# Maxima taken ahead of weight pieces, a second buffer for the probabilities' low part, and a later third score bank in an eight-core two-layer attention kernel

## The chip, the cores and the metric

The kernel runs on all eight cores of one Trainium2 chip. Each core does its own share and no core waits for another. The metric is the device time in microseconds of the slowest core. Engines are named as the profile names them: PE (TensorE), DVE (VectorE), ACT (ScalarE), POOL (GpSimd), SP (SyncE, which only issues DMAs).

## The reference, cut to what matters

```
x  = L0_attn_x                                   # 4 x 256 x 512
xn = layernorm(x)
s  = attention(xn; wq, wk, wv, wo)               # 32 heads of 16, rotary, causal softmax
g  = silu(expert_ffn(xn; gate, 8 experts))       # one expert for each token, by the largest gate
x  = x + s * g
xn = layernorm(x)
s  = gqa_attention(xn; w_qkv, w_dense)           # 32 query heads, 8 key/value heads, rotary, causal
g  = silu(lora_ffn(xn; router, A, B))            # the best two of 4 low-rank experts
out = x + s * g
```

## The kernel before, in words

A core has one batch element (256 tokens, as two tiles of 128) and computes the output of one of its two tiles. Layer 0 is done for both tiles, layer 1 for the core's own tile.

**Precision.** Each fp32 matrix is carried as two f16 matrices, a high and a low part. For weights, ACT writes the high part (L510) and then DVE the low part (L701), piece by piece. A piece is 512 KB, staged in one of six slots; there are 32 pieces. SP issues the DMA of piece i once the low part of piece i-6 is done (L409). `until[name]` is the number of pieces up to a named weight, `split_by` the list of counts by which the layer-0 loop splits pieces, `split(n)` does all pieces up to n.

**Layer-0 attention** goes through eight groups of four heads (k = 0 to 7), software-pipelined. For group k:

- `turn_qk` (PE, L1154 and L1172) turns queries and keys into one PSUM bank; ACT takes the queries out (`turned`, L613), DVE the keys (`k_turned`, L979 and L980).
- `scores` (PE, L1195 to L1207) makes the scores with queries on partitions, in three banks' worth, alternating between the two banks of psS. Bank u may be written only when the maximum of bank u-2 is taken. DVE's `maxima` reduces each bank (L993) and writes the negated maxima into the queries' rows, so that a second product comes out shifted.
- `turn_q` (PE) turns the queries with their maxima, which waits for all three maxima of the group; ACT takes them out (`with_maxima`, L618).
- `scores_t` (PE, L1222 to L1237) makes the scores again with keys on partitions, in three banks of psBW.
- `softmax` (ACT) makes the exponentials twice: as f16 (L629, the high part) and as fp32 into p32 (L637). POOL subtracts one from the other (`low_parts`, L478) into p_lo. In layer 0 there is one p_lo buffer, so POOL waits until the values of the group before have been read.
- `values` (PE, L1264 to L1268) multiplies probabilities by values into psO, DVE divides (`outputs`, L1003 and L1011). For each pair of groups PE turns the result into psW (`turn_chunk`, L1283), ACT and DVE split it (`chunk_hi` L643, `chunk_lo` L1026). psW is also the bank of the expert products.

Beside the attention each iteration does one unit of the expert layer: twelve 128x512 products on PE (`unit_product`, L1141) and one scaled addition on DVE (`job(0, "expert", k)`, L921), and splits two weight pieces.

Every engine's queue is written out by hand, in order. Iteration k of `run0` is, before the change:

- PE: turn_q(k); turn_chunk (k = 3, 5, 7); scores(k+1) banks 0 and 1; turn_qk(k+2); scores(k+1) bank 2; scores_t(k); expert k; values(k-1).
- DVE: three maxima(k+1); chunk_lo (k = 3, 5, 7); one piece; k_turned(k+2); expert k; outputs(k-1); (k = 7: low_rest, DVE's half of the last low part, L1019); one piece.
- ACT: with_maxima(k); chunk_hi; one piece; turned(k+2); softmax(k); one piece.
- POOL: low_parts(k), whenever it may.

Ahead of the loop stands `lead`: `sel` and two `gather` steps for the expert layer, `chosen` (transposes on PE, two evictions on ACT, L573 and L574) and the last weight piece of expert 0. After it come unit 8 (into psT), the values of group 7, `split_y` (L580 and L870), the output projection (`out0`, L1121) and `y` (L1420 and L1423).

## Time and profile before

| what | value |
|---|---|
| median of 3 timed runs | 210.88 us (209.94 to 213.71) |
| profiled execution, its own time | 211.76 us |
| its span on the slowest core, core 6 | 209.9 us |
| spans of the eight cores | 191.8 to 209.9 us |
| busy, core 6 | PE 161.6, DVE 139.7, ACT 104.7, POOL 58.1 us |
| chain that ended last | PE 47%, DVE 29%, issue 9%, DMA 5%, ACT 4% |

Times in the profile count from the start of a core's span. "Busy" counts instructions that compute. A wait is written "engine line waited <- engine line that released it". PEclk is the granted TensorE clock as a share of 2.4 GHz.

### The profile page before, as it was taken

What the parts mean: (1) busy time and instruction counts of PE and PEld (TensorE: products, weight loads), DVE (VectorE), ACT (ScalarE), POOL (GpSimd) and SP (SyncE); (2) the same over time, 40 slices, a digit from 0 to 9 for tenths busy, and PEclk for the clock granted to TensorE, in tenths of its full rate; (3) what the DMA queues carried; (4) which work ended last, traced back from release to release, by engine and by line L of the source; (5) the groups of instructions that cost most, each with busy time, mean ns of one, the idle gap of its engine ahead of it and who ended that gap; (6) DMA issues with size and microseconds to landing.
All of it is one profiled execution on the core that took longest, in us unless ns stands there. A gap on an engine that the chain in (4) does not pass through costs nothing.

```text
span 209.9 us, 3389 instructions; the slowest of 8 cores (191.8 to 209.9 us)
## 1 busy us (share of the span) xinstructions
PE 161.6 (77%) x1273; PEld 90.0 (43%) x1273; DVE 139.7 (67%) x256; ACT 104.7 (50%) x147; POOL 58.1 (28%) x56
## 2 busy tenths in 40 slices
PE   4998798569497595949959297798949977877681
PEld 1544245345255353525536155353226744654340
DVE  4567954755956859496594937496796488556943
ACT  2359573545455083733527256536142476877410
POOL 7402222100505023050320505060110221877700
PEclk9998888856758687675767658888886889998566
DMA  4984996023050441404234050431000000000001
GB/s 153 208 284 139 257 243 220 5 97 103 8 187 5 81 122 61 139 3 126 73 52 151 0 196 9 136 70 48 0 0 0 0 3 0 3 0 3 2 0 50
DMA packets 5199, 16.99 MB, mean 81 GB/s; under 512 B 576, under 2 KB 832, under 8 KB 5184
## 3 DMA queue, kind: packets, MB, share of 16 engines
q1 hardware_dynamic: 5184, 16.78, 27.7%
q8 instruction: 10, 0.16, 0.3%
q14 instruction: 5, 0.04, 0.1%
HBM read 16.52 MB, written 0.26 MB: 80 GB/s over the span
## 4 chain that ended last, share of the span: by engine, by line
PE 47%; DVE 29%; issue 9%; DMA 5%; ACT 4%; POOL 2%; SPq 1%; DVEq 1%; POOLq 0%
PE psBW L1141 14%; DVE w_all L701 13%; PE psS L1121 6%; DMA slots<-in_w_qkv 5%; PE psBW L1121 3%; DVE ffn L921 3%; PE psBW L1225 3%; PE psO L1121 3%; DVE qs L993 2%; PE psS L1207 2%; PE psBW L1237 2%; PE psBW L1233 2%; PE psS L1205 2%; PE psBW L1222 1%; DVE attn L1011 1%
## 5 line engine op out<-in xcount | busy, mean ns | idle before, releaser
L478 POOL TENSOR_TENSOR p_lo<-p,p_his 128x1536 f16<-128x1536 f32 (+2 forms) x11 | 29.7, 2699 | 85.3 <-PE psO L1268 63.0
L701 DVE SCALAR_TENSOR_TENSOR w_all<-slots,w_all 128x1024 f16<-128x1024 f32 x20 | 41.1, 2055 | 4.9 <-ACT w_all L510 4.9
L629 ACT ACTIVATE p_his<-psBW 128x1536 f16<-128x1536 f32 (+1 forms) x14 | 17.7, 1266 | 34.8 <-PE psBW L1237 34.8
L1141 PE MATMUL psBW<-w_all,xs 128*128 128x512 f16 x96 | 31.2, 492 | 2.1 <-DVE aT L1026 2.1
L993 DVE TENSOR_REDUCE qs<-psS 128x2 f16<-128x512 f32 (+1 forms) x40 | 26.2, 689 | 5.1 <-PE psS L1207 3.3
L1205 PE MATMUL psS<-mask_qk,identb 128*128 128x256 bf16 x32 | 10.0, 314 | 20.9 <-DVE qs L993 19.9
L921 DVE SCALAR_TENSOR_TENSOR ffn<-psBW,mine,ffn 128x512 f32 (+1 forms) x8 | 6.0, 750 | 25.4 <-PE psBW L1141 25.4
L510 ACT ACTIVATE w_all<-slots 128x1024 f16<-128x1024 f32 x20 | 21.1, 1053 | 2.5 <-DMA slots<-in_w_qkv 2.5
L637 ACT ACTIVATE p<-psBW 128x1536 f32<-128x1536 f32 (+1 forms) x16 | 19.8, 1237 | 0.0
L1141 PEld LDWEIGHTS psBW<-w_all,xs 128*128 (+1 forms) x96 | 11.6, 125 | 17.8 <-issue 17.8
L618 ACT ACTIVATE qmT<-psT 128x512 f16<-128x512 f16 (+1 forms) x16 | 7.8, 490 | 14.2 <-PE psT L1154 14.2
L1205 PEld LDWEIGHTS psS<-mask_qk,identb 128*128 128x128 bf16 x32 | 3.4, 106 | 23.6 <-DVE qs L993 22.3
L1121 PE MATMUL psS<-w_o,aT 128*128 128x512 f16 x36 | 12.0, 479 | 1.3 <-DVE aT L1026 1.3
L1264 PEld LDWEIGHTS psO<-vs,p_his 128*128 128x128 f16 x144 | 11.7, 98 | 2.0 <-issue 1.8
L1264 PE MATMUL psO<-vs,p_his 128*128 128x17 f16 x144 | 12.5, 173 | 0.1
L1266 PE MATMUL psO<-vs,p_his 128*128 128x16 f16 x144 | 12.3, 171 | 0.0
L1266 PEld LDWEIGHTS psO<-vs,p_his 128*128 128x128 f16 x144 | 11.5, 98 | 1.8 <-issue 1.8
L1154 PE MATMUL psT<-ident,qs 128*128 128x128 f16 x80 | 9.5, 241 | 2.0 <-DVE kT L980 1.6
L1268 PE MATMUL psO<-vs,p_lo 128*128 128x17 f16 x128 | 10.9, 171 | 0.0
L1268 PEld LDWEIGHTS psO<-vs,p_lo 128*128 128x128 f16 x128 | 10.0, 97 | 0.0
L470 POOL TENSOR_TENSOR qs<-p,qs 128x512 f16<-128x512 f32 (+1 forms) x4 | 4.2, 1044 | 20.3 <-ACT qs L557 20.3
L1225 PE MATMUL psBW<-qmT,kT 128*128 128x256 f16 x32 | 9.3, 393 | 0.0
(237 smaller groups left out, 338.4 us busy)
## 6 DMA issues: line engine op xcount, KB each, us to landing
slots<-in_w_exp SPq DMA_DIRECT2D x16, 512.0 KB, 4.8
slots<-in_w_qkv SPq DMA_DIRECT2D x6, 512.0 KB, 9.5
slots<-in_w_o SPq DMA_DIRECT2D x4, 512.0 KB, 4.9
slots<-in_w_q SPq DMA_DIRECT2D x2, 512.0 KB, 4.2
x<-in_x SPq DMA_DIRECT2D x2, 256.0 KB, 3.4
slots<-in_w_kv SPq DMA_DIRECT2D x1, 512.0 KB, 4.2
slots<-in_bias SPq DMA_DIRECT2D x1, 256.0 KB, 4.6
slots<-in_w_b SPq DMA_DIRECT2D x1, 256.0 KB, 3.6
```

Of the source, the lines that this page charges most:

```text
L478: pool.tensor_tensor(low_place(x)[:, 0:w], exact_place(x)[:, 0:w], high_place(x)[:, 0:w], ALU.subtract).then_inc(s["p_lo"], 1)
L510: act.activation(dst[:, 0], src, ACT.Copy, scale=WS).then_inc(s["w_hi"], 1)
L629: act.activation(high_place(x), src, ACT.Exp, scale=scale).then_inc(s["p_hi"], 1)
L637: act.activation(exact_place(x), src, ACT.Exp, scale=scale).then_inc(s["p32"], 1)
L701: dve.scalar_tensor_tensor(out=dst[:, 1], in0=src, scalar=WS, in1=dst[:, 0], op0=ALU.mult, op1=ALU.subtract).then_inc(s["w_lo"], 1)
L993: dve.tensor_reduce(out, src, AX.X, ALU.max, negate=True).then_inc(s["s_max"], 1)
L1121: last_ = pe.matmul(out, lhs[:, i, c, at], w[:, j, c, lo:lo + out.shape[1]], start=start and (c, i, j) == steps[0], stop=(c, i, j) == step ...
L1141: last_ = pe.matmul(out, xs[i][c][:, at], w[:, j, c, :], start=(c, i, j) == steps[0], stop=(c, i, j) == steps[-1])
L1205: pe.matmul(bank[:, :, P:SEQ], identb[:], mask_qk[:].unsqueeze(1).broadcast_to([P, 2, P]), start=True, stop=False, skip_group_check=True)
L1264: pe.matmul(o_ps[:, i, h, :], high_place(x)[:, at:at + P], vs[l][:, kt, v, 0:HD + 1], start=kt == 0, stop=False, skip_group_check=True)
L1266: pe.matmul(o_ps[:, i, h, 0:HD], high_place(x)[:, at:at + P], vs[l][:, kt, v, HD + 1:VW], start=False, stop=False, skip_group_check=True)
L1268: last = pe.matmul(o_ps[:, i, h, :], low_place(x)[:, at:at + P], vs[l][:, kt, v, 0:HD + 1], start=False, stop=kt == t, skip_group_check=True)
```

## The change

1. **DVE order in `run0`.** Iteration k becomes: maxima(k+1) of banks 0 and 1; one piece; maxima(k+1) of bank 2; chunk_lo; k_turned(k+2); one piece; expert k; outputs(k-1). The second piece of the iteration stood behind outputs(k-1) before. low_rest(7) comes after the loop.
2. **PE order in `run0`.** turn_q(k); scores(k+1) banks 0 and 1; turn_qk(k+2); turn_chunk; scores_t(k); scores(k+1) bank 2; expert k; values(k-1).
3. **ACT order in `run0`.** with_maxima(k); one piece; turned(k+2); chunk_hi; softmax(k); one piece. ACT is one piece further ahead of DVE than before: one more piece is split ahead of the loop.
4. **Second buffer.** In layer 0 the low parts of odd groups go to the place of w_o1, a weight that is loaded later. POOL and low_rest then wait for the values of two groups before, and not of the one before (`last_low`).
5. **Lead.** `chosen` goes behind turn_qk(1), the last piece of expert 0 behind the maxima of group 0 on DVE.
6. **Weights in HBM** are laid out by piece, so that each 512 KB transfer reads one contiguous block; before, it read 4 KB from each of 128 rows (of 8 KB for the 512-wide weights).

The diff (host lines that only repeat a pattern are left out):

```diff
--- before.py
+++ after.py
@@ -198,7 +198,7 @@
         def weight(name, dst, src, at, width):
             step = SLOT // width
             for c in range(0, CH, step):
-                pieces.append((dst[:, :, c:c + step, at:at + width], src[:, c:c + step, :]))
+                pieces.append((dst[:, :, c:c + step, at:at + width], src[c // step]))
             until[name] = len(pieces)
 
         def small_weight(name, dst, src):
@@ -236,7 +236,7 @@
             return s[f"staged{i % SLOTS}"], 16 * (i // SLOTS + 1)
 
 
-        split_by = [until["exp0"] + k for k in range(2 * GROUPS + 1)]
+        split_by = [until["exp0"] + k for k in range(2 * GROUPS + 2)]
 
         class Pieces:
             count = WHOLE
@@ -287,7 +287,7 @@
         start = [("norm0", 0), ("norm0", 1), ("turn", 0, 0), ("turn", 0, 1), ("keep_warm", 3), ("flags",), ("natural",), W[4], ("proj", 0, 0, 0), W[5], ("proj", 0, 1, 0),
                  ("stack", 0, 0, 0), W[6], ("small", 0), ("choose", 0), ("stack", 0, 1, 0), W[7], ("proj", 0, 0, 1), ("ranks",), W[8], ("proj", 0, 1, 1),
                  ("stack", 0, 0, 1), W[9], ("proj", 0, 0, 2), ("stack", 0, 1, 1), ("proj", 0, 1, 2)]
-        lead = [("sel",), ("gather", 0), ("gather", 1), ("chosen",), W[until["exp0"]]]
+        lead = [("sel",), ("gather", 0), ("gather", 1)]
 
         between = [("out0_rest", 1), ("gate", 1), ("out0", 0), ("y", 0), ("out0_rest", 0), ("weigh", 1), ("resid", 1), ("var", 1), ("gate", 0), ("weigh", 0), ("norm1", 1), ("resid", 0), ("var", 0),
                    ("turn", 1, 1), ("keep_warm", 6), ("norm1", 0), ("high", until["o1"]), W[until["o1"] - 1], ("proj", 1, 1, 0), ("turn", 1, 0), ("stack", 1, 1, 0), ("proj", 1, 1, 1), ("high", N),
@@ -374,7 +374,9 @@
 
         def low_place(x):
 
-            if x.layer == 0 or x.group % 2 == 0:
+            if x.layer == 0 and x.group % 2 == 1:
+                return w_o1[:].rearrange("p i c n -> p (i c n)")[:, 0:3 * 512]
+            if x.group % 2 == 0:
                 return p_lo[:, 0:512 * score_banks(x.layer)]
             return kT[0][:].rearrange("p j r n -> p (j r n)")
 
@@ -385,6 +387,10 @@
 
             w = 512 * score_banks(x.layer)
             return w if x.n not in SHARED else w // 2
+
+        def last_low(x):
+
+            return max(x.n - 1, 0) if x.layer == 0 else max(GROUPS, x.n - 1)
 
         def last_in_place(x):
 
@@ -473,8 +479,8 @@
                 w = low_share(x)
 
                 pool.wait_ge(s["p32"], x.n + 1)
-                if x.n:
-                    pool.wait_ge(s["pv"], last_in_place(x))
+                if last_low(x):
+                    pool.wait_ge(s["pv"], last_low(x))
                 pool.tensor_tensor(low_place(x)[:, 0:w], exact_place(x)[:, 0:w], high_place(x)[:, 0:w],
                                    ALU.subtract).then_inc(s["p_lo"], 1)
 
@@ -644,19 +650,22 @@
 
             def run0(these):
                 turned(these[0])
-                for x in banked(lead, (2, 6)):
+                for x in banked(lead, (2,)):
                     job(*x)
+                split(split_by[0])
                 turned(these[1])
+                job(6, "chosen")
+                split(split_by[1])
                 for k in range(GROUPS):
                     with_maxima(these[k])
+                    split(split_by[2 * k + 2])
+                    if k + 2 < GROUPS:
+                        turned(these[k + 2])
                     if k > 2 and k % 2 == 1:
                         chunk_hi(these[k - 2])
-                    split(split_by[2 * k + 1])
-                    if k + 2 < GROUPS:
-                        turned(these[k + 2])
                     softmax(these[k], 0)
                     softmax(these[k], 1)
-                    split(split_by[2 * k + 2])
+                    split(split_by[2 * k + 3])
                 job(0, "split_y", 0)
                 split(until["kv1"])
                 job(0, "split_y", 1)
@@ -979,9 +988,9 @@
                 dve.tensor_copy(dst[0:BLK, :, 0, :], src[0:BLK])
                 dve.tensor_copy(dst[BLK:P, :, 1, :], src[BLK:P]).then_inc(s["k_t"], 1)
 
-            def maxima(x):
+            def maxima(x, lo=0, hi=3):
                 at, first, q = maxima_before(x.n), GROUP * x.group, qs[x.layer]
-                for j in range(score_banks(x.layer)):
+                for j in range(lo, min(hi, score_banks(x.layer))):
 
                     dve.wait_ge(s["s_ps"], at + j + 1)
                     if x.layer == 0 and j == 0:
@@ -1015,7 +1024,7 @@
                 lo, hi = low_share(x), 512 * score_banks(x.layer)
 
                 dve.wait_ge(s["p32"], x.n + 1)
-                dve.wait_ge(s["pv"], last_in_place(x))
+                dve.wait_ge(s["pv"], last_low(x))
                 dve.tensor_tensor(low_place(x)[:, lo:hi], exact_place(x)[:, lo:hi], high_place(x)[:, lo:hi],
                                   ALU.subtract).then_inc(s["p_lo_rest"], 1)
 
@@ -1034,26 +1043,29 @@
 
             def run0(these):
                 k_turned(these[0])
-                for x in banked(lead, (2, 6)):
+                for x in banked(lead, (2,)):
                     job(*x)
-                maxima(these[0])
+                maxima(these[0], 0, 2)
                 k_turned(these[1])
+                maxima(these[0], 2, 3)
+                split(split_by[0])
                 dve.wait_ge(s["first"], 1)
                 loaded.append(dve.value_load(first[0:1, 0:1], min_val=1, max_val=EXPERTS))
                 for k in range(GROUPS):
                     if k + 1 < GROUPS:
-                        maxima(these[k + 1])
+                        maxima(these[k + 1], 0, 2)
+                    split(split_by[2 * k + 1])
+                    if k + 1 < GROUPS:
+                        maxima(these[k + 1], 2, 3)
                     if k > 2 and k % 2 == 1:
                         chunk_lo(these[k - 2])
-                    split(split_by[2 * k + 1])
                     if k + 2 < GROUPS:
                         k_turned(these[k + 2])
+                    split(split_by[2 * k + 2])
                     job(0, "expert", k)
                     if k:
                         outputs(these[k - 1])
-                    if k == GROUPS - 1:
-                        low_rest(these[k])
-                    split(split_by[2 * k + 2])
+                low_rest(these[GROUPS - 1])
                 job(0, "split_y", 0)
                 job(7, "expert", EXPERTS)
                 job(0, "split_y", 1)
@@ -1172,7 +1184,7 @@
                         last = pe.transpose(tT[:, at:at + P], ks0[:, t, h:h + 2, :].rearrange("p h k -> p (h k)"), ident16[:])
                 last.then_inc(s["t1"], 1)
 
-            def scores(x, between):
+            def scores(x, lo=0, hi=3):
                 l, k, n = x
                 used = maxima_before(n)
 
@@ -1181,11 +1193,9 @@
                 elif k % (GROUPS // 2) == 0:
                     pe.wait_ge(s["q_in"], k // (GROUPS // 2) + 1)
                     pe.wait_ge(s["k_in"], 2 * (k // (GROUPS // 2) + 1))
-                for i in range(score_banks(l)):
+                for i in range(lo, min(hi, score_banks(l))):
                     u = used + i
                     free(1 + u % 2)
-                    if i == score_banks(l) - 1:
-                        between()
                     if u > 1:
 
                         pe.wait_ge(s["s_max"], u - 1)
@@ -1483,27 +1493,30 @@
 
             def run0(these):
 
-                def between(n):
-                    if n < GROUPS:
-                        turn_qk(these[n])
-
                 turn_qk(these[0])
-                for x in banked(lead, (2, 6)):
+                for x in banked(lead, (2,)):
                     job(*x)
                 pe.wait_ge(s["first"], 1)
                 loaded.append(pe.value_load(first[0:1, 0:1], min_val=1, max_val=EXPERTS))
-                scores(these[0], lambda: between(1))
+                scores(these[0], 0, 2)
+                turn_qk(these[1])
+                job(6, "chosen")
+                scores(these[0], 2, 3)
                 for k in range(GROUPS):
 
                     pe.wait_ge(s["s_max"], maxima_before(k + 1))
                     if k + 1 < GROUPS:
                         pe.wait_ge(s["k_t"], k + 2)
                     turn_q(these[k]).then_inc(s["t2"], 1)
+                    if k + 1 < GROUPS:
+                        scores(these[k + 1], 0, 2)
+                    if k + 2 < GROUPS:
+                        turn_qk(these[k + 2])
                     if k > 2 and k % 2 == 1:
                         turn_chunk(these[k - 2])
+                    scores_t(these[k])
                     if k + 1 < GROUPS:
-                        scores(these[k + 1], lambda: between(k + 2))
-                    scores_t(these[k])
+                        scores(these[k + 1], 2, 3)
                     job(0, "expert", k)
                     if k:
                         values(these[k - 1])
@@ -1516,13 +1529,13 @@
             def run1(these):
 
                 pe.wait_ge(s["at_lo0"], CH)
-                scores(these[0], lambda: None)
+                scores(these[0])
                 for x in beside1[0]:
                     job(*x)
                 for k in range(GROUPS + 1):
 
                     if k + 1 < GROUPS:
-                        scores(these[k + 1], lambda: None)
+                        scores(these[k + 1])
                     if k < GROUPS:
 
                         pe.wait_ge(s["s_max"], maxima_before(these[k].n + 1))
@@ -1578,6 +1591,11 @@
 
         return w.T.reshape(CH, P, -1).transpose(1, 0, 2)
 
+    def whole(w):
+
+        step = SLOT // w.shape[0]
+        return chunks(w).reshape(P, CH // step, step, -1).transpose(1, 0, 2, 3)
+
     bias = np.zeros((P, 512), np.float32)
     bias[B_EXP:B_EXP + EXPERTS] = v["L0_ffn_expert_b"]
     bias[B_O] = v["L1_attn_b_dense"]
...
-        "w_exp": np.stack([chunks(w) for w in v["L0_ffn_expert_w"]]),
-        "w_o0": chunks(v["L0_attn_wo"]),
+        "w_exp": np.stack([whole(w) for w in v["L0_ffn_expert_w"]]),
+        "w_o0": whole(v["L0_attn_wo"]),
...
```

## Rows read from the trace of the kernel before

**Rows 1.** Spans and mean granted clock of three cores:
```profile
core 1: 199.4 us, clock 0.879
...
core 4: 194.5 us, clock 0.913
...
core 6: 209.9 us, clock 0.764
```

**Rows 2.** Groups by line, core 6: count | busy, mean ns | idle before, releaser:
```profile
L701 DVE SCALAR_TENSOR_TENSOR w_all<-slots,w_all 128x1024 f16<-128x1024 f32 x20 | 41.1, 2055 | 4.9 <-ACT w_all L510 4.9
...
L1205 PE MATMUL psS<-mask_qk,identb 128*128 128x256 bf16 x32 | 10.0, 314 | 20.9 <-DVE qs L993 19.9
```

**Rows 3.** PE's waits, core 6, 52.7 to 127.0 us: total, times, longest:
```profile
PE psS L1205 <- DVE qs L993: 17.7, 6, 3.8
PE psBW L1283 <- DVE attn L1011: 1.0, 2, 0.5
```

**Rows 4.** Busy time by stretch, core 6, last columns PEclk, DMA share, GB/s:
```profile
52.70:127.00 74.30, 55.62 (x445) 31.73 (x443) 50.95 (x58) 35.47 (x38) 18.17 (x6) 0.68 0.30 85
127.00:136.20 9.20, 6.26 (x72) 3.72 (x69) 6.03 (x6) 5.64 (x6) 3.09 (x1) 0.81 0.25 73
...
173.00:192.00 19.00, 15.11 (x228) 10.50 (x227) 11.98 (x28) 14.33 (x21) 11.49 (x6) 0.99 0.01 2
```

**Rows 5.** Timeline of core 6, iteration k = 4: start, duration, instruction:
```profile
89.78 3.09 POOL L478 TENSOR_TENSOR p_lo<-p,p_his 128x1536 f16<-128x1536 f32 x1 [9.13 <-PE psO L1268]
...
90.19 3.77 DVE L701 SCALAR_TENSOR_TENSOR w_all<-slots,w_all 128x1024 f16<-128x1024 f32 x1
...
95.48 0.70 DVE L993 TENSOR_REDUCE qs<-psS 128x2 f16<-128x512 f32 x1 [0.32 <-PE psS L1207]
```

**Rows 6.** Timeline of core 6, softmax of group 0 and POOL's first low part:
```profile
50.78 1.45 ACT L637 ACTIVATE p<-psBW 128x1536 f32<-128x1536 f32 x1
...
52.30 3.10 POOL L478 TENSOR_TENSOR p_lo<-p,p_his 128x1536 f16<-128x1536 f32 x1 [14.05 <-ACT p L637]
```

**Rows 7.** PE's waits, core 6, 127 to 140 us (iteration k = 7):
```profile
PE psBW L1141 <- DVE aT L1026: 2.1, 1, 2.1
PE psBW L1283 <- DVE attn L1011: 0.9, 1, 0.9
```

**Rows 8.** Timeline of core 6, a chunk_lo and a keys' copy on DVE:
```profile
83.62 0.41 DVE L1026 SCALAR_TENSOR_TENSOR aT<-psBW,aT 128x256 f16<-128x256 f32 x1
...
98.11 0.43 DVE L980 COPY kT<-psT 64x512 f16<-64x512 f16 x1
```

**Rows 9.** The chain of core 6, a third score bank at a clock of 0.8:
```profile
82.41 0.31 PE psS L1205
82.71 0.26 PE psS L1207
```

**Rows 10.** Timeline of core 6, the lead and the first turn with maxima:
```profile
37.27 1.42 DVE L859 CAST xs<-psBW 128x256 f16<-128x256 f32 x4 [1.22 <-PE psBW L1386]
...
39.59 1.23 DVE L701 SCALAR_TENSOR_TENSOR w_all<-slots,w_all 128x1024 f16<-128x1024 f32 x1 [0.90 <-ACT w_all L510]
...
43.69 0.58 PE L1154 MATMUL psT<-ident,qs 128*128 128x128 f16 x4 [1.64 <-DVE kT L980]
```

**Rows 11.** Timeline of core 6, DVE and PE behind the loop:
```profile
136.67 3.31 PE L1141 MATMUL psT<-w_all,xs 128*128 x12
...
139.35 1.21 DVE L701 SCALAR_TENSOR_TENSOR w_o<-slots,w_o 128x1024 f16<-128x1024 f32 x1
...
141.09 0.74 DVE L921 SCALAR_TENSOR_TENSOR ffn<-psT,mine,ffn 128x512 f32<-128x512 f32 x1
```

**Rows 12.** The chain of core 6, the first weights' landing:
```profile
3.60 10.85 DMA slots<-in_w_qkv
```

**Rows 13.** SP's waits of core 6: total, times, longest:
```profile
SPq L409 <- DVE w_all L701: 104.6, 19, 9.5
```

**Rows 14.** Busy time by stretch, core 4, three iterations:
```profile
71.40:102.60 31.20, 20.86 (x245) 13.47 (x242) 26.64 (x33) 18.41 (x21) 9.29 (x3) 1.00 0.29 93
```

More of the change, by code:

```diff
@@ L1589 @@
         "w_small": chunks(np.concatenate([v["L0_ffn_gate_w"], v["L1_ffn_router_w"], v["L1_ffn_A"].reshape(-1, C)])),
-        "w_qkv0": np.stack([chunks(v["L0_attn_wq"]), chunks(v["L0_attn_wk"]), chunks(v["L0_attn_wv"])]),
+        "w_qkv0": np.stack([whole(v["L0_attn_wq"]), whole(v["L0_attn_wk"]), whole(v["L0_attn_wv"])]),
         "bias": bias,
-        "w_exp": np.stack([chunks(w) for w in v["L0_ffn_expert_w"]]),
-        "w_o0": chunks(v["L0_attn_wo"]),
-        "w_q1": chunks(w_qkv1[:512]),
-        "w_kv1": chunks(w_qkv1[512:]),
-        "w_o1": chunks(v["L1_attn_w_dense"]),
+        "w_exp": np.stack([whole(w) for w in v["L0_ffn_expert_w"]]),
+        "w_o0": whole(v["L0_attn_wo"]),
+        "w_q1": whole(w_qkv1[:512]),
+        "w_kv1": whole(w_qkv1[512:]),
+        "w_o1": whole(v["L1_attn_w_dense"]),
         "w_b": np.concatenate([lora_b, lora_b]),
```

## The prediction

> **What bounds the kernel now.** I read the cores first. Core 6 is the slowest, and it runs at a mean granted clock of 0.764, while core 4, at 0.913, ends 15 us earlier [rows 1]. The metric is set by the slow core, so all terms below are those of core 6. Then I read the groups by line, looking for idle time on PE, since PE has the largest share of the chain. Two things stand out [rows 2]. PE stands 19.9 us before the third score bank (L1205), released by DVE's maxima. And a weight piece on DVE (L701) takes 2.06 us in the mean, while a single one takes 1.23 [rows 10]. The list of PE's waits places the first: six waits with 17.7 us together between 52.7 and 127.0 us, plus 1.0 us for the chunk's transposes [rows 3]. In that stretch PE is busy for 55.6 of 74.3 us [rows 4]; 55.6 + 17.7 + 1.0 is the whole of it. The six intervals from one expert addition to the next take 12.4 us each, and PE has nothing else to wait for.
>
> The timeline shows why DVE is late [rows 5]. PE's values end; that releases POOL's low part (89.78 to 92.87) and, through outputs, DVE's second weight piece. The piece starts 0.4 us after POOL and ends at 93.96, 1.1 us after POOL: 3.77 us in place of 1.23, so some 2.55 us are stall. Behind it stand the maxima, and behind them PE's third bank.
>
> The Trainium skill ("SBUF — State Buffer", section "Who interferes with whom") says that a VectorE instruction with two SBUF inputs and a GpSimd instruction that reads SBUF exclude each other, and that the first to issue holds the port while the other fully blocks. By that rule, the trace agrees for the case in which POOL is first; no row shows DVE first against a low part.
>
> **The loop.** The second piece now stands behind the third maximum and k_turned; the maxima of banks 0 and 1 stand directly behind outputs. By the time PE has done scores_t, bank 0 is long reduced, so the third bank has no wait. The 17.7 us go, and so does the 1.0 us for the transposes, as these now stand behind two score banks and eight transposes. What is late next? I look at three floors for the six intervals.
>
> (a) PE with its clock unchanged: 55.6 us [rows 4]. To it comes a new wait. psW is free for expert k only after chunk_lo(k-2), which now stands behind the third maximum (k = 3 and 5). At a clock of 0.81 the third bank takes 0.57 us [rows 9], then DVE needs 0.70 [rows 5] + 0.41 [rows 8] + 0.1 of handing over, while PE would be ready at once: 1.2 us each, 2.3 us for two. Together 57.9 us.
>
> (b) PE at a steady 0.81. In this stretch the mean clock is 0.68, below the 0.81 of iteration 7, which has no wait for maxima [rows 4]. If the clock's falls come from the 3 us pauses, they go too. All of it scaled is 55.6 x 0.68 / 0.81 = 46.7, with the new waits 49 us; since the short value products will not follow the clock fully, I call this floor 50 us.
>
> (c) DVE: 51.0 us busy with all its stalls [rows 4], plus about 0.5 us an interval of handing over: 54 us. Without the six stalls of 2.55 it would be 39 us and no floor. Are the stalls still there? With two buffers POOL starts right behind ACT's p32, as it does for group 0 [rows 6], 2.9 us after scores_t (two exponentials of 1.45 us). DVE's second piece starts after the third bank, its maximum, and k_turned (0.85 us by two copies as in [rows 8]): about 2.3 us after scores_t, 2.8 us with chunk_lo, and later at a halved clock. So DVE is first by 0.1 to 0.6 us and not stalled, but where it loses once, it is 2.5 us late, and the next one is likely to lose too. DVE would then give the pace with 9 us an interval.
>
> I take 55 us: near (c) and between (a) and (b), since the lead over POOL is thin. The saving is 19.3 us; bounds 14 (new waits larger than (a) by 2 us) and 25 (b).
>
> **Iteration 7.** It has no maxima. PE waits 2.1 us for chunk_lo and 0.9 us for the transposes [rows 7], as DVE first ends a stalled piece. Now one piece (1.22 us) stands ahead of chunk_lo, and ACT's chunk_hi stands behind one weight split. I expect 0.8 us of wait in place of 3.0 and take -2.0 (bounds -0.5 and -3).
>
> **Lead.** Before, DVE takes the last piece of expert 0 (39.59 to 40.82) after ACT's split, which stands behind two evictions of chosen; then three maxima, then k_turned(1), and PE's first turn with maxima starts at 43.69 [rows 10]. Now DVE goes from the gather's eviction (end 38.69) to two maxima (40.0), k_turned(1) (40.85; ACT has its input out by about 39.8, as turn_qk(1) follows the two banks at once) and the third (41.5): PE starts at about 41.6. -2.1 us (bounds 0 and -3). The piece and a register load of about 0.4 us follow before the next maxima; scores(1) need them only for their third bank, behind scores_t(0).
>
> **Behind the loop.** Before, a weight piece (139.35) stands between low_rest and the first split_y, and the addition of unit 8 starts at 141.09, though its product ends at 139.98 [rows 11]. The piece is now taken inside the loop; the addition starts with its product. -1.2 us (bounds 0 and -2). low_rest itself waits no longer than before, as it stands behind outputs(6).
>
> **Edits at nothing.** ACT does one piece more ahead of the loop; it has 35.5 us busy in 74.3 [rows 4] and needs pieces no earlier than they land: SP itself waits 104.6 us for free slots [rows 13]. If that cover were gone, each piece would cost about what it costs DVE, 1.2 us. The contiguous layout matters where a transfer ends last: the first weights, 10.85 us [rows 12]. Each partition's share of a piece stays 4 KB either way, so I take 0, bounds -1.5 and +1.5.
>
> **Clock elsewhere.** Denser matmuls may hold core 6 at 0.81 in the stretch from 173 us, where it is at 0.99 now with 15.1 us of PE busy [rows 4]: +1.5 (bounds 0 and +3.5). The Trainium skill ("TensorE: Matmul & The Clock Gate", section "Seeing it yourself") says that a limiter takes the whole die to 13/16 of the clock once three of its cores run dense matmuls. By that rule, the trace agrees with the 0.81 and differs in that core 4, on the same die, was well above it [rows 1].
>
> **The sum**, against the profiled execution's own 211.8 us (span 209.9 and 1.9 around it): -19.3 - 2.0 - 2.1 - 1.2 + 0 + 1.5 = -23.1, so 188.7 us. That execution was 0.9 us above the median of the runs shown, so I say 188 us.
>
> **Rivals.**
> - *The POOL race is lost and the chunk waits grow.* DVE is then stalled in every interval, and in odd ones chunk_lo comes so late that PE waits 3 us and more. Loop 62 to 66 us, total 196 to 200 us. For it: the margin of 0.1 us in odd iterations. Against: each stall now has the expert product (over 3 us) [rows 11] beside it. 0.18.
> - *The clock rises everywhere, or the slowest core isn't capped.* Floor (b), or a core like 1 (199.4 us) sets the time: at full clock the intervals are 10.4 us with 7.0 us of PE busy [rows 14], so about 1.5 to 2.5 us each go, with the other terms 182 to 184 us. 0.14.
> - *The wait only moves.* DVE's work is the same and PE waits at turn_q or at the expert for the same 3 us; only the lead and the tail give something: 206 to 209 us, within 2%. Against: DVE has 39 us of unstalled work for 74. 0.07.
> - *Slower: the first weights land late.* If contiguous 512 KB blocks serve all eight cores worse, the 10.85 us of [rows 12] and the transfers behind them to 35 us grow. The gain of 23 us is used up when these 30 us take 1.8 times as long; at twice, the total is about 218 us. No row speaks for it. 0.04.
> - *Forecast*, 184 to 193 us: 0.57.
>
> **Chances and range.** 2% (4 us) is about what a measurement of this kernel can tell from no change. Faster by more: forecast, first and second rival, 0.89. Within: 0.07. Slower: 0.04. The range takes the forecast, the second rival down to 181 and most of the first: 181 to 200 us.
>
> **What the changed profile would show.** Right: no wait of PE at L1205 for L993 over 0.5 us in the loop; two waits of about 1.2 us at L1141 for L1026; POOL's low part released by ACT's p32 and not by PE's psO; L701 near 1.22 us in the mean; PEclk 0.8 in the loop on a core that now has 0.68; first turn with maxima near 41.6 us; intervals of 8.3 to 9.5 us. Wrong: L701 still near 2 us, PE waiting for aT or the maxima for more than 10 us in total, a clock that falls in spite of a busy PE, or first weights that land after 15 us.

## Result and profile after

The changed kernel takes 182.58 us (median of 10 runs, 181.77 to 182.94) beside 213.03 us for the kernel before (10 runs, 209.94 to 213.98). The ratio is 0.864, 95% interval 0.859 to 0.869. Against the median shown at first (210.88 us) that is 0.864 × 210.88 = 182.2 us where 188 was forecast: 13.6% less time where 10.9% was expected. It lies in the stated range of 181 to 200 us, below the 184 to 193 us of the forecast proper. In some later comparisons the kernel before came out at two levels, about 213 and about 202 us, with the granted clock of the slowest core lower at the first; I compare at one level and name it.

The spans and clocks of the changed kernel's cores, as in [rows 1]:

```profile
core 4: 179.1 us, clock 0.785
...
core 6: 181.3 us, clock 0.780
```

Before, core 6 was 15 us behind core 4; now all eight lie between 178.7 and 181.3 us, and core 6 went from 209.9 to 181.3 us. That is the pair I follow. The groups by line, as in [rows 2] (lines have moved: L701 is now L710, L1205 L1215, L1141 L1153, L1026 L1035, L921 L930, L993 L1002):

```profile
L710 DVE SCALAR_TENSOR_TENSOR w_all<-slots,w_all 128x1024 f16<-128x1024 f32 x20 | 24.8, 1240 | 2.6 <-ACT w_all L516 2.4
...
L1215 PE MATMUL psS<-mask_qk,identb 128*128 128x256 bf16 x32 | 9.8, 307 | 1.3 <-issue 0.8 <-DVE qs L1002 0.5
```

A weight piece on DVE takes 1.24 us in the mean where it took 2.06, and of PE's 19.9 us of waiting for maxima ahead of the third bank 0.5 us are left. PE's waits in the loop and its tail (51.8 to 110 us), and the busy time by stretch, as in [rows 3, 4, 7]; the first stretch is the six intervals from the addition of expert 0 to that of expert 6:

```profile
PE psBW L1153 <- DVE aT L1035: 3.7, 3, 1.5
```
```profile
51.80:99.30 47.50, 44.56 (x448) 27.60 (x447) 37.26 (x59) 34.75 (x38) 20.27 (x7) 0.81 0.40 133
...
143.00:162.00 19.00, 16.14 (x223) 11.01 (x223) 11.03 (x27) 14.16 (x21) 11.85 (x6) 0.81 0.01 2
```

Six intervals take 47.5 us where they took 74.4. PE does the same matmuls in 44.6 us busy instead of 55.6, at a steady clock of 0.81 instead of 0.68, and waits 2.9 us (3.7 less 0.8 in iteration 7) instead of 18.7. DVE is busy for 37.3 us instead of 51.0: 13.7 us of stall are gone. The timeline of iteration k = 4 shows how, as in [rows 5]:

```profile
80.91 1.23 DVE L710 SCALAR_TENSOR_TENSOR w_all<-slots,w_all 128x1024 f16<-128x1024 f32 x1
82.85 0.75 DVE L930 SCALAR_TENSOR_TENSOR ffn<-psBW,mine,ffn 128x512 f32 x1 [0.71 <-PE psBW L1153]
```
```profile
81.90 3.21 POOL L484 TENSOR_TENSOR p_lo<-p,p_his 128x1536 f16<-128x1536 f32 x1 [5.51 <-ACT p L643]
```

The piece starts 1.0 us ahead of POOL and isn't stalled; it is POOL that takes 3.21 us and not 3.10. The low part is released by ACT's p32. DVE then has time to wait for PE's product, so PE sets the pace now.

Term by term on core 6, measured between the same instructions of both traces:

| stretch | before | after | change | forecast |
|---|---|---|---|---|
| to the gather's eviction on DVE | 37.27 | 39.52 | +2.25 | 0 |
| from there to the first turn with maxima | 6.42 | 4.16 | -2.26 | -2.1 |
| from there to the addition of expert 0 | 8.97 | 8.09 | -0.88 | 0 |
| six intervals | 74.37 | 47.48 | -26.89 | -19.3 |
| iteration 7 | 9.21 | 7.54 | -1.67 | -2.0 |
| to the addition of unit 8 | 4.85 | 3.78 | -1.07 | -1.2 |
| the rest of the span | 68.81 | 70.73 | +1.92 | +1.5 |
| sum | 209.9 | 181.3 | -28.6 | -23.1 |

### The profile page after: what moved, and what is told of

Same layout as the page of the kernel before. It is cut to its first block, busy times and chain, and to the rows that moved or that the text cites. A ratio compares the mean times of both kernels' runs of the same rounds, so it can differ in the third digit from the quotient of the medians.

```text
span 181.3 us, 3396 instructions; the slowest of 8 cores (178.7 to 181.3 us)
## 1 busy us (share of the span) xinstructions
PE 152.3 (84%) x1273; PEld 85.9 (47%) x1273; DVE 124.5 (69%) x256; ACT 104.4 (58%) x147; POOL 58.4 (32%) x56
## 4 chain that ended last, share of the span: by engine, by line
PE 71%; DVE 14%; issue 5%; ACT 4%; DMA 3%; DVEq 0%; SPq 0%
PE psBW L1153 14%; PE psS L1133 9%; PE psO L1133 4%; PE psBW L1133 4%; PE psS L1217 3%; DMA const<-in_const 3%; PE psT L1166 2%; PE psBW L1144 2%; PE psBW L1235 2%; PE psBW L1247 2%; PE psBW L1243 2%; DVE w_o L710 2%; PE psO L1278 2%; PE psO L1276 2%; PE psS L1144 2%
## 5 line engine op out<-in xcount | busy, mean ns | idle before, releaser
L484 POOL TENSOR_TENSOR p_lo<-p,p_his 128x1536 f16<-128x1536 f32 (+1 forms) x7 | 19.2, 2747 | 33.9 <-ACT p L643 33.9
L1153 PE MATMUL psBW<-w_all,xs 128*128 128x512 f16 x96 | 26.6, 437 | 3.7 <-DVE aT L1035 3.7
L1002 DVE TENSOR_REDUCE qs<-psS 128x2 f16<-128x512 f32 (+1 forms) x40 | 26.2, 692 | 5.0 <-PE psS L1217 3.9
L710 DVE SCALAR_TENSOR_TENSOR w_all<-slots,w_all 128x1024 f16<-128x1024 f32 x20 | 24.8, 1240 | 2.6 <-ACT w_all L516 2.4
L635 ACT ACTIVATE p_his<-psBW 128x1536 f16<-128x1536 f32 (+1 forms) x14 | 17.7, 1266 | 7.7 <-PE psBW L1247 7.3
L516 ACT ACTIVATE w_all<-slots 128x1024 f16<-128x1024 f32 x20 | 21.1, 1053 | 0.5 <-DMA slots<-in_w_qkv 0.5
L1153 PEld LDWEIGHTS psBW<-w_all,xs 128*128 (+1 forms) x96 | 10.2, 109 | 18.0 <-issue 17.9
L484 POOL TENSOR_TENSOR w_o<-p,p_his 128x1536 f16<-128x1536 f32 (+1 forms) x4 | 12.0, 3000 | 16.3 <-ACT p L643 16.3
L1133 PE MATMUL psS<-w_o,aT 128*128 128x512 f16 x36 | 12.6, 499 | 1.2 <-DVE aT L1035 1.2
L930 DVE SCALAR_TENSOR_TENSOR ffn<-psBW,mine,ffn 128x512 f32 (+1 forms) x8 | 6.0, 751 | 10.8 <-PE psBW L1153 10.8
L1276 PEld LDWEIGHTS psO<-vs,p_his 128*128 128x128 f16 x144 | 11.5, 99 | 1.8 <-issue 1.8
L1215 PE MATMUL psS<-mask_qk,identb 128*128 128x256 bf16 x32 | 9.8, 307 | 1.3 <-issue 0.8
L1012 DVE RECIPROCAL recip<-psO 128x8 f32<-128x8 f32 (+1 forms) x16 | 3.1, 193 | 9.0 <-PE psO L1278 9.0
L1166 PEld LDWEIGHTS psT<-ident,qs 128*128 128x128 f16 x80 | 6.3, 106 | 6.2 <-issue 2.8
L1120 PE MATMUL psO<-ones 128*128 128x512 f16 x15 | 5.8, 555 | 2.8 <-DVE ones L1102 2.8
```

The lines of the kernel that those rows point to most:

```text
L484: pool.tensor_tensor(low_place(x)[:, 0:w], exact_place(x)[:, 0:w], high_place(x)[:, 0:w], ALU.subtract).then_inc(s["p_lo"], 1)
L516: act.activation(dst[:, 0], src, ACT.Copy, scale=WS).then_inc(s["w_hi"], 1)
L635: act.activation(high_place(x), src, ACT.Exp, scale=scale).then_inc(s["p_hi"], 1)
L710: dve.scalar_tensor_tensor(out=dst[:, 1], in0=src, scalar=WS, in1=dst[:, 0], op0=ALU.mult, op1=ALU.subtract).then_inc(s["w_lo"], 1)
L1002: dve.tensor_reduce(out, src, AX.X, ALU.max, negate=True).then_inc(s["s_max"], 1)
L1133: last_ = pe.matmul(out, lhs[:, i, c, at], w[:, j, c, lo:lo + out.shape[1]], start=start and (c, i, j) == steps[0], stop=(c, i, j) == step ...
```

## Experiments

Two questions are open. Which part of the change carries the loop's gain: the piece's place on DVE, the second buffer, or the third bank's place on PE? And how much of it is the clock?

**One buffer.**

```
 def low_place(x):
-    if x.layer == 0 and x.group % 2 == 1: return w_o1 ...
-    if x.group % 2 == 0:
+    if x.layer == 0 or x.group % 2 == 0:
         return p_lo ...
 def last_low(x):
-    return max(x.n - 1, 0) if x.layer == 0 else max(GROUPS, x.n - 1)
+    return x.n             if x.layer == 0 else max(GROUPS, x.n - 1)
```

> The changed kernel with one buffer for the low part in layer 0, as before (POOL and low_rest wait for the values of the group before). Theory A, the buffer matters: POOL's low part starts with the end of the values again, DVE's first piece of the next iteration starts 1 to 2 us behind it and is stalled for 1.5 to 2.5 us, the third maximum and chunk_lo come late, ratio to the kernel before 0.875 to 0.90. Theory B, the order alone carries the gain: the same stall is there (L710 near 1.8 us in the mean), but it lies while PE does scores_t, so PE waits no more than now; ratio 0.86 to 0.87.

187.35 us, ratio 0.880 (0.876 to 0.884), at theory A's lower end. But the stall moved as theory B said. DVE and POOL of core 4 in one interval:

```profile
78.17 1.29 DVE L1000 TENSOR_REDUCE qs<-psS 128x4 f16<-128x512 f32 x2 [0.20 <-PE psS L1206]
79.38 2.28 DVE L708 SCALAR_TENSOR_TENSOR w_all<-slots,w_all 128x1024 f16<-128x1024 f32 x1
```
```profile
77.48 3.10 POOL L482 TENSOR_TENSOR p_lo<-p,p_his 128x1536 f16<-128x1536 f32 x1 [8.02 <-PE psO L1276]
```

POOL starts with the values' end again; the outputs and the first two maxima pass beside it, and the next piece is stalled by 1.05 us. PE waits for no maximum, only for aT: 6.3 us against 3.7.

**Second piece behind outputs.**

```
-    split(split_by[2 * k + 2])
     job(0, "expert", k)
     if k: outputs(these[k - 1])
+    split(split_by[2 * k + 2])
```

> The changed kernel, but DVE's second piece of an iteration stands behind outputs again, as before. Theory A, the piece's place is the gain: it is stalled by POOL, the first two maxima come 1.2 to 3 us later, PE waits at the third bank or at turn_q, ratio 0.89 to 0.93. Theory B, with the low part started from p32 the piece meets only its last 1 us, and the third bank stands behind scores_t, so the maxima have time: PE's waits grow by less than 1 us an iteration, ratio 0.865 to 0.88.

189.96 us, ratio 0.892 (0.889 to 0.896), at theory A's lower end. In the loop and its tail PE waits 5.9 us for aT and 1.1 us for maxima, and the clock in the six intervals is 0.75.

**Third bank ahead of scores_t.**

```
     turn_qk(these[k + 2])
+    scores(these[k + 1], 2, 3)
     turn_chunk(these[k - 2])
     scores_t(these[k])
-    scores(these[k + 1], 2, 3)
```

> The changed kernel, but PE makes the third bank ahead of the chunk's transposes and scores_t, as before. Theory A, the third bank's place matters: PE waits at it for the first maximum, 0.5 us and more in each of seven iterations, ratio 0.875 to 0.89. Theory B, the maxima are early enough once no stalled piece is ahead of them: the wait at the third bank is below 0.2 us, and since the third maximum and with it chunk_lo come earlier, the waits of 1.2 to 1.5 us for chunk_lo shrink; ratio 0.855 to 0.868.

183.28 us, ratio 0.860 (0.857 to 0.864): theory B. PE waits 0.9 us for maxima in all and 2.6 instead of 3.7 us for aT. With the other parts in place, the third bank's place is worth nothing that can be measured.

**Both undone.**

The edit is that of the two experiments above, one buffer and second piece behind outputs, put together.

> The changed kernel with both undone: one buffer, and the second piece behind outputs. What stays is the third bank's place, ACT one piece ahead, the lead and the layout. The stall of 2.5 us is back ahead of the maxima. If the stalled piece on the way to the maxima is the cause: DVE has 8.6 to 9 us of work an interval against PE's 7.9, PE waits 1 to 2 us an iteration at the third bank, ratio 0.89 to 0.93, and the granted clock in the loop may fall below 0.81 in places. If the third bank's place is enough to hide it: ratio below 0.875.

206.71 us, ratio 0.970 (0.967 to 0.974): both together cost far more than I expected (the two single ones add to 4.4 points, the pair costs 10.6). The whole stall is back ahead of the maxima:

```profile
84.13 3.10 POOL L482 TENSOR_TENSOR p_lo<-p,p_his 128x1536 f16<-128x1536 f32 x1 [10.67 <-PE psO L1276]
```
```profile
84.54 3.77 DVE L708 SCALAR_TENSOR_TENSOR w_all<-slots,w_all 128x1024 f16<-128x1024 f32 x1
```

The first maximum starts behind that piece, at 88.23 us.

**The buffer, the second piece and the third bank undone.**

The edit is that pair again, with the third bank ahead of scores_t as in the third experiment. What stays of the change is the lead, ACT one piece ahead, the first piece between the maxima, the chunk's later place and the layout.

> The changed kernel with one buffer, the second piece behind outputs and the third bank ahead of scores_t: of the change only the lead, ACT one piece ahead, the chunk's order and the layout are left. If the loop's gain is in those three: the loop takes 12 us an interval as before and only the lead (2.3 us) and the tail's first part (0 to 1 us) remain, ratio 0.975 to 0.99; and against 0.970 with the third bank late, that bank's place is worth 0 to 2 per cent. If ACT's lead or the layout carried some of the gain: ratio below 0.965.

212.92 us (212.38 to 213.14) against 213.8 us for the kernel before at the same level (median of four): 0.996. (Set against runs of the kernel before at the 202 us level the ratio is 1.049, interval 1.030 to 1.068.) The loop is that of before, 74.5 us, with L708 at 2.06 us and 20.1 us of waiting for maxima. So the loop's gain is in the three parts that were undone; what stays gives nothing in the loop by itself. The expectation of 0.975 to 0.99 isn't met. The lead's gain is there: from the gather's eviction to the addition of expert 0 core 4 takes 11.1 us, core 6 of the kernel before 15.4. But its start is 1.8 us later, what follows unit 8 takes 1.2 us more, and iteration 7 takes 11.6 us and not 9.2. In iteration 7 DVE now has the stalled piece (3.40 us) and one more (1.21 us) ahead of chunk_lo, which stood directly behind the stalled one before. PE waits 3.2 us for chunk_lo instead of 2.1, and the mean clock there is 0.72 instead of 0.81.

**The buffer alone, on the kernel before.**

The edit is the second buffer's part of the change, and nothing else of it, put into the kernel before.

> The kernel before, with the second buffer for the low part alone. Theory A, the buffer alone helps: the low part starts with the end of p32, 1 to 1.5 us ahead of the values' end, so DVE's second piece behind outputs is stalled 1 to 1.5 us less in each of seven intervals; DVE is on the path, so 6 to 10 us in all; ratio 0.955 to 0.975. Theory B, POOL's start isn't what matters: ratio 0.99 to 1.0, with L701 near 2.05 us in the mean.

199.18 us (193.18 to 200.71, runs at both levels). At the 213 us level it is 200.1 against 213.8 us, 13.7 us less; the ratio at the 202 us level is 0.954 (0.934 to 0.974). That is theory A and better. L707 takes 1.56 us in the mean, PE waits 9.7 us for maxima.

**Filling the pauses, on the kernel before.**

```
     def between(n):
         if n < GROUPS: turn_qk(these[n])
+        if 2 < n < GROUPS + 2:
+            pe.wait_ge(s["p32"], n - 2)      # psB is free
+            for bank in (3, 4, 5): free(bank)
+            keep_warm(psB[:, 0, :], 7)
```

> The kernel before, with seven dummy 128x512 matmuls on PE where it would wait for the maxima (into a bank of psB that scores_t overwrites), behind turn_qk in iterations 1 to 6 of layer 0 and at k = 0. They add work and take no dependency away. Theory A, the pauses make the clock fall and the clock is a part of the gain: PEclk in the loop goes from 0.68 to about 0.8, PE's own stretch of each interval (third bank, scores_t, expert) goes from 7.3 to about 5.7 us; 5 to 9 us in all, ratio 0.955 to 0.975. Theory B, the clock is set by something else: PEclk stays near 0.7 and the ratio is 1.0 to 1.02.

205.97 us (192.82 to 206.89): 206.7 against 213.8 us at the upper level, 192.8 and 196.1 against 202.5 at the lower. Both times less with more work. The upper pair is 0.967, as theory A has it. The six intervals of its slowest core (core 2), and those of the run with the three parts undone (core 4), which has like pauses without the fill:

```profile
54.88:119.79 64.91, 57.07 (x489) 31.84 (x487) 50.64 (x58) 35.18 (x38) 18.22 (x6) 0.81 0.33 96
```
```profile
50.12:124.60 74.48, 54.32 (x447) 31.13 (x445) 50.61 (x58) 35.06 (x38) 18.28 (x6) 0.70 0.29 86
```

42 matmuls more, and the clock is 0.81 in place of 0.70 (0.68 on core 6 of the kernel before). Twelve such matmuls take 3.15 us at 0.81, so the 42 take 11.0 us, and the old work takes 46.1 us of PE where it took 55.6. DVE's stalls are untouched (L701 at 2.06 us). The stretch is 9.5 us shorter than before: the pauses cost twice, once as waits, once by the clock at which PE works behind them. The second is shown here by itself.

How the clock falls can be read around one wait of core 6 in the kernel before, the third bank and the 3 us behind it:

```profile
70.34 0.40 PE L1205 MATMUL psS<-mask_qk,identb 128*128 128x256 bf16 x1 [3.27 <-DVE qs L993]
70.00:73.00 3.00, 2.66 (x13) 1.68 (x14) 2.68 (x4) 0.00 (x0) 0.00 (x0) 0.50 0.60 106
```

In the 3 us of the wait itself, 67 to 70 us, the clock stood at 0.81; behind it PE works at 0.50 (1.2 GHz). But core 2 of the same execution has waits of the same length (18.9 us in all) and a mean clock of 0.95 in its six intervals:

```profile
84.17 0.28 PE L1205 MATMUL psS<-mask_qk,identb 128*128 128x256 bf16 x1 [3.44 <-DVE qs L993]
84.00:87.00 3.00, 2.83 (x20) 1.81 (x21) 2.99 (x6) 1.20 (x1) 0.00 (x0) 1.00 0.52 175
```

There the clock stays at 1.00 behind five of the six waits and falls to 0.50 at the last. With the fill there is no fall in the six intervals, on core 2 (0.81 throughout) or on core 4 (1.00 throughout; 60.9 us, where core 4 of the kernel before takes 66.4 at a mean of 0.90). So the falls go with the pauses, but not every pause brings one; why core 6 has more of them isn't shown.

The six intervals of the slowest core in each run, all at the 213 us level. The mean of a piece is over all 20 expert pieces of the run, of which 12 lie in the six intervals; "all back" is the run with the three parts undone:

| run | six intervals | PEclk | mean of a piece on DVE | PE for maxima | PE for aT |
|---|---|---|---|---|---|
| before | 74.4 | 0.68 | 2.06 | 17.7 | - |
| all back | 74.5 | 0.70 | 2.06 | 20.1 | - |
| piece back, one buffer | 68.6 | 0.72 | 2.04 | 11.5 | 4.5 |
| before, filled | 64.9 | 0.81 | 2.06 | 6.7 | - |
| before, two buffers | 59.6 | 0.78 | 1.56 | 9.7 | - |
| piece back | 54.5 | 0.75 | 1.39 | 1.1 | 4.6 |
| one buffer | 49.7 | 0.79 | 1.51 | 0 | 3.8 |
| changed kernel | 47.5 | 0.81 | 1.24 | 0 | 2.9 |
| third bank early | 47.3 | 0.81 | 1.25 | 0.5 | 1.4 |

The piece's place and the buffer stand in for each other. From 68.6 us, the piece's place alone gives 18.9, the buffer alone 14.1, both 21.1. The third bank's place gives 5.9 us where neither is made and nothing where both are.

**The layout, beside the changed kernel itself on one chip.**

```
-    pieces.append((dst[:, :, c:c + step, at:at + width], src[c // step]))
+    pieces.append((dst[:, :, c:c + step, at:at + width], src[:, c:c + step, :]))
```

The first of the two runs is the changed kernel, with no edit; the second has the edit above.

> The changed kernel itself, as the measure for the three beside it. Ratio 0.86 to 0.87.

> The changed kernel with the weights laid out as before, 4 KB from each of 128 rows. If the layout is nothing, as forecast: the same time as the changed kernel within 0.5 per cent. If contiguous blocks land faster where a transfer ends last: 1 to 2 us slower (ratio higher by 0.005 to 0.01), with transfers of 4.8 us to landing in place of 3.9. If they land later at the start, where the changed kernel's first products came 2 us later in its profile: 1 to 2 us faster.

Here the kernel before takes 202.93 us. The changed kernel takes 171.92 us, 0.854 (0.844 to 0.863): 31 us less at the lower level too. With the old layout it takes 172.47 us, 0.855 (0.845 to 0.864): no difference, although expert pieces land sooner with the new one (3.7 against 6.1 us in the median of the slowest core). In the six intervals of the slowest core of either run no engine waits for one. Nor does the layout explain the 2.25 us of later start: the gather's eviction is at 35.68 us with the new and 36.20 us with the old one on core 1. The cores of the kernel before alone lie between 34.2 and 39.1 us at that point. In the first trace of the changed kernel core 6's constants landed at 7.25 us, and a first product took 4.28 us where the others took 3.2.

The trace of the changed kernel on this chip shows the race that the first rival spoke of. PE works near a clock of 1.0 here (0.96 to 1.00 in the six intervals), so PE's part of an interval is shorter. DVE goes from one instruction to the next without waiting, and its second piece starts just when POOL starts the low part. Core 4, its DVE and then its POOL, in the timeline:

```profile
67.78 4.17 DVE L710 SCALAR_TENSOR_TENSOR w_all<-slots,w_all 128x1024 f16<-128x1024 f32 x1
```
```profile
67.77 3.10 POOL L484 TENSOR_TENSOR w_o<-p,p_his 128x1536 f16<-128x1536 f32 x1 [2.80 <-ACT p L643]
```

Core 0, the same two engines:

```profile
67.82 1.23 DVE L710 SCALAR_TENSOR_TENSOR w_all<-slots,w_all 128x1024 f16<-128x1024 f32 x1
71.95 0.75 DVE L930 SCALAR_TENSOR_TENSOR ffn<-psBW,mine,ffn 128x512 f32 x1 [2.90 <-PE psBW L1153]
```
```profile
67.82 4.17 POOL L484 TENSOR_TENSOR w_o<-p,p_his 128x1536 f16<-128x1536 f32 x1 [2.81 <-ACT p L643]
```

On core 4 POOL is first by 0.01 us and the piece takes 4.17 us; on core 0 the piece is unharmed and POOL takes 4.17. But the expert's addition, L930, comes at 71.97 and at 71.95 us: on core 0 DVE waits 2.90 us for PE before it. In both the interval's mean clock is 0.83, with a fall to 0.50 behind PE's wait for chunk_lo, and the slower product covers the stall. So the lost race cost this interval nothing that can be read.

Where the clock doesn't fall, it costs. With the old layout core 6 loses the race twice running (4.18 and 3.79 us). Its second such interval, and the same one on core 7 of that run, which loses none:

```profile
68.36:77.10 8.74, 7.31 (x86) 4.55 (x85) 8.62 (x10) 7.05 (x8) 3.11 (x1) 1.00 0.41 120
67.08:73.53 6.45, 6.45 (x85) 4.25 (x82) 6.18 (x11) 5.22 (x6) 1.92 (x2) 1.00 0.45 151
```

The two intervals take 10.0 and 8.7 us at a clock of 1.00, against 8.35 and 6.45 us on core 7. In the one after them PE waits 2.4 us for the late outputs and the clock falls (mean 0.67): 10.2 against 8.3 us. The six intervals take 48.3 us where six of the eight cores take 42.4, and this core ends last, at 170.8 us; the others span 164.5 to 170.0 us.

**chunk_lo first.**

```
-    split(split_by[2 * k + 1])
-    if k + 1 < GROUPS: maxima(these[k + 1], 2, 3)
-    if k > 2 and k % 2 == 1: chunk_lo(these[k - 2])
+    if k == GROUPS - 1: chunk_lo(these[k - 2])
+    split(split_by[2 * k + 1])
+    if 2 < k < GROUPS - 1 and k % 2 == 1: chunk_lo(these[k - 2])
+    if k + 1 < GROUPS: maxima(these[k + 1], 2, 3)
```

and on ACT chunk_hi ahead of the piece for k = 7.

> The changed kernel with chunk_lo ahead of the third maximum for k = 3 and 5, and ahead of the piece (chunk_hi ahead of ACT's) for k = 7. PE's waits for aT, 3.7 us, are what is left of DVE in the loop. If they are real: they go to below 0.8 us, and the time falls by 2.5 to 3 us, ratio 0.85 to 0.855. If another wait takes their place (the third maximum late, PE at turn_q): no change.

169.46 us (165.19 to 172.76) on the same chip, too wide for a ratio with an interval; 2.5 us below the changed kernel's median. PE's waits for aT fell from 5.2 to 2.3 us. The traces say it more sharply: on the cores whose clock is 1.00 throughout in both runs, the six intervals take 41.2 us where the changed kernel's take 42.4, and iteration 7 takes 6.1 and not 7.6.

**The same with the third bank early.**

The edit is the last one together with the third experiment's.

> The same with the third bank ahead of the chunk's transposes and scores_t. The third maximum can then be taken right behind the piece, but now stands behind chunk_lo, which waits for ACT's chunk_hi: about the time of the run with chunk_lo first, 0.848 to 0.856; if PE's third bank waits for the first maximum, 0.5 us an iteration more.

169.31 us (168.74 to 170.63), ratio 0.843 (0.837 to 0.849), with 1.9 us for aT and 1.0 us for maxima. Its interval and the changed kernel's overlap a little; its slowest run is 0.2 us below the changed kernel's fastest. Against chunk_lo first alone nothing is gained: the six intervals take 42.7 us and not 41.2.

**chunk_lo first, and the second piece ahead of the keys.** On top of the chunk_lo edit above:

```
+    split(split_by[2 * k + 2])
     if k + 2 < GROUPS: k_turned(these[k + 2])
-    split(split_by[2 * k + 2])
```

> As the run with chunk_lo first, and besides DVE takes its second piece ahead of k_turned, 0.85 us earlier. In the changed kernel the piece starts 0.1 to 1 us ahead of POOL's low part, and on one core of eight it started 0.01 us behind it and took 4.17 us. With 0.85 us more lead no piece is stalled by a low part that starts beside it, so no piece over 2.3 us on any core, and the keys come 0.4 to 0.9 us ahead of the next turn. If that race costs anything in the slowest core: 0 to 1 us faster than with chunk_lo first, ratio 0.83 to 0.85. If the keys come late: PE waits at the next turn for k_turned, 0.3 us or more an interval, and it is slower.

179.25 us (178.76 to 179.65) at the 213 us level (213.5 us for the kernel before, 0.840), on another chip than the runs of the changed kernel at that level (182.58, its fastest 181.77). PE's waits in the loop, 50 to 108 us, of core 1:

```profile
PE psBW L1297 <- DVE attn L1022: 0.5, 1, 0.5
```

Of waits for DVE only these 0.5 us in iteration 7 are left, and the longest piece on any core takes 1.52 us. The six intervals take 45.0 us on every core, at the same clock of 0.81 at which the changed kernel takes 47.3 to 47.5, and iteration 7 takes 6.7 and not 7.5 us: together the 3.3 us between the medians. That it beats the other two variants isn't shown, as they ran at another level.

## Why the prediction was right, and where it missed

The time lies in the range, near its low end, and the mechanism is the one named: the second piece on DVE, stalled by POOL, stood ahead of the maxima. The size of the loop's gain was missed (26.9 us, forecast 19.3, bounds 14 and 25); the 2.25 us of later start, not forecast either, hide a part of that miss in the total.

- *The stall and its port.* Right: 3.77 us with POOL first, 1.23 with DVE first, and then POOL takes longer. By the Trainium skill's rule that the prediction sets beside [rows 5] ("SBUF — State Buffer", section "Who interferes with whom": the first to issue holds the port for the whole instruction), the traces agree for both orders; the second was open.
- *What is late next.* The step that missed is the choice of 55 us among the floors (a), (b) and (c). It took (c), DVE's pace with its stalls still there, as the near one, on the ground that the lead over POOL is thin. At the clock of 0.81 the lead held in all but one piece of 1.62 us, and DVE had 10 us to spare in 47.5. What set the end was floor (b), named and estimated at 50 us: the same matmuls at a steady 0.81. It too was a little high, 47.5 measured. The mean of 0.68 that it scales is taken over time, pauses included. In the pause shown above the clock stood at 0.81 and behind it PE worked at 0.50, so the work gained more than the step from 0.68 to 0.81. Of the 26.9 us, 15.8 are waits (18.7 less 2.9) and 11.1 the rest, nearly all of it the same work done faster (PE busy 55.6 to 44.6). The run with filled pauses shows the second part alone: with the pauses filled the clock of [rows 4] doesn't fall. That like pauses leave core 2 at 1.00 stays unexplained.
- *New waits for chunk_lo.* Right, and a little small: 1.2 us each forecast, 2.9 us for two measured. With chunk_lo ahead of the third maximum, at a clock near 1.0, they fall from 3.5 to 2.3 us; with the second piece ahead of the keys as well, at 0.81, none is left.
- *Iteration 7, lead, behind the loop, clock elsewhere.* Each within about 0.4 us in the table. The first turn with maxima was to be near 41.6 us; it is at 43.68, as the start came 2.25 us later. The 0.9 us from there to the addition of expert 0 were not forecast.
- *The layout at nothing.* Right: 171.92 and 172.47 us side by side.
- *The start.* 2.25 us later on core 6 in this execution, not forecast. The layout makes no such difference, and the cores of one execution of the kernel before differ by 5 us at that point; what sets it on a core is open.
- *First rival.* It did not come at the clock of 0.81. At a clock near 1.0, where PE is quicker and DVE has less time to spare, its race is lost on one core of eight in each of the two traces. One loss was covered by a slower product; two in a row cost 5.9 us in the six intervals and made that core the last. So the prediction's "where it loses once, the next one is likely to lose too" has one case for it and one against.
- *Second rival.* Floor (b), which it names first, set the loop, and its 182 to 184 us holds the 182.6 measured. Its figure was worked out from a core at full clock, which no core had in the loop of that run, so that it fits is partly luck; but the forecast's own sum with floor (b), 50 us in place of 55, gives about 183 us too. It had 0.14, and the forecast around (c) 0.57.
- *The cap.* The rule cited in the prediction ("TensorE: Matmul & The Clock Gate", section "Seeing it yourself", of the Trainium skill: a whole die at 13/16 once three of its cores run dense matmuls) fits the changed kernel better than the one before: with denser matmuls all eight cores stand at 0.81 in the loop. On the chip of the layout comparison they stand at 0.96 to 1.00 there with the same kernel, so the rule doesn't hold of every run.

## What to carry to other kernels

When an engine of the main chain waits, look for the one stalled instruction ahead of the releasing one, and ask both what stalls it and what stands behind it: moving it behind the urgent work gave 18.9 us by itself, moving its opponent in time 14.1, both together 21.1. Count a pause of TensorE twice where the clock falls behind it, as a wait and as slower work; seven dummy matmuls in each pause tell how large the second part is. When a wait goes away, take as the next floor the engine with the least time to spare, and not the one whose risk is most visible. Keep that risk as a rival, and look for it on every core: here it cost nothing at one clock and 5.9 us on one core at another.

## What the runs showed that I hadn't expected

- Adding 42 matmuls to the six intervals made them 9.5 us shorter, with the granted clock at 0.81 instead of 0.68.
- Two instructions that start within 0.01 us of each other can go either way: the loser takes 4.17 us in place of 1.23 if it is DVE's piece, or 4.17 in place of 3.10 if it is POOL's low part.
- The gain is 30 to 31 us at either level: 213.0 to 182.6 us, and 202.9 to 171.9 us, where the changed kernel's cores have mean clocks of 0.90 to 0.96.
- Waits of the same length left the clock of core 2 at 1.00 five times of six, while that of core 6 in the same execution had a mean of 0.68.
